# Second attention with the values stationary and the softmax shares spread ahead of them

## The chip, the cores and the metric

The kernel runs on all 8 cores of one Trainium2 chip, each core on one batch row of 256 tokens x 128 channels, with no traffic between cores. The metric is the device time of the slowest core, in microseconds (us). A core has five engines with queues of their own: TensorE (PE, matrix products, with its weight loads PEld), VectorE (DVE), ScalarE (ACT), GpSimd (POOL) and SyncE (SP), which issues the transfers. They wait for one another by semaphores.

## The reference

Four layers, each a residual with a layer norm before and after. The change touches the third one only.

```python
x = x + _layernorm(_L0_attn_ref(_layernorm(x), ...))     # gated delta rule, 16 heads
x = x + _layernorm(_L0_ffn_ref(_layernorm(x), ...))
x = x + _layernorm(_L1_attn_ref(_layernorm(x), ...))     # softmax attention: the second one
x = x + _layernorm(_L1_ffn_ref(_layernorm(x), ...))      # 8 experts, top 2

# _L1_attn_ref: 256 tokens, 128 channels, 16 heads of 64
q, k, v = (einsum('btc,hcd->bhtd', x, W) for W in (Wq, Wk, Wv))
scores = einsum('bhtd,bhsd->bhts', q, k) / 8 + bias      # bias by distance, causal mask
w = softmax(scores)
out = einsum('bhts,bhsd->bhtd', w, v)                    # (token, head x 64)
return out @ Wp + bp
```

All of it is in fp32.

## The kernel before, in words

The work of each engine is one list written out by hand; the order of the calls at the foot of each engine's block is the order of its queue. Products go to eight banks of PSUM (128 partitions x 512 columns). `banks.take` hands them out in turn; `begin` waits on TensorE until the bank's last user has read it, `banks.filled` counts products done, `banks.used` counts readings done. A step moved among TensorE's calls thus also shifts which bank each later step gets.

In the second attention the 256 tokens are two groups g of 128 (the causal mask lets group 0 see one block b of keys, group 1 two), and the 16 heads are eight pairs j, each of two heads of equal parity (`pair(j)`). For a pair:

- `score_two(g, j)` (TensorE, L684) makes the scores of pairs j and j+1, in two halves of the rows;
- `finish(g, j)` (VectorE, L1540) adds the bias and finds the row minimum of the negated scores;
- `exps(g, j)` (ScalarE, L1179) makes the exponentials and their row sums, into one of four buffers `probs`;
- `turn(g, j)` (TensorE, L695) transposes them, `keep(g, j)` (ScalarE, L1188) copies them to `PT`.

For half h of the heads (eight heads, one bank): `values(g, h)` (TensorE, L708) multiplies, for each head, the turned exponentials (stationary, 128 x 128) with the values (moving, 64 columns), so that tokens lie on partitions; `normalise(g, h)` (VectorE, L1551 and L1555) inverts the sums and multiplies them in, per token and head, into `AO`; `attn_turn(g)` transposes `AO` in four blocks per half (TensorE, L341) and ScalarE copies each half to `AOT` (L974). `attn_out(g)` (TensorE, L721 and L726) multiplies `AOT` with Wp, eight products for eight pairs of neighbouring heads, the last four waiting for the second half.

Then come the statistics and the residual (`add_moments`, `add_output`, `norm_moments`, `norm_output`; VectorE L112, L114, L1457, L125, with two small steps of ScalarE at L118 and L120 between) and the experts: `moe_norm` transposes the normed tokens, `moe_logits`, `moe_top`, `moe_ranks` and `moe_gates` make the gates, `moe_experts` the eight products, `moe_mix` (VectorE, L1599 and L1602) their sum. The experts' first steps for group 0 stand among the attention's last steps for group 1.

## Time and profile before

| | us |
|---|---|
| median of 3 runs (169.10 to 169.31) | 169.19 |
| the profiled execution | 169.17 |
| its span on the slowest core, first to last instruction | 167.4 |
| TensorE busy | 130.0 |
| VectorE busy | 98.7 |
| ScalarE busy | 88.2 |
| spans of the eight cores | 166.0 to 167.4 |

Busy times are shares of the whole span; which engine sets the time changes from stage to stage, so the rows below are read by stage. The times of all rows are of the slowest core and count from the span's start. The second attention's products run from about 106 to 152, the experts' from there to the end. A timeline's row merges instructions that follow one another; the start of the next row less its own start is what the block takes in the queue, while its busy time counts the last product's way through the array too.

### The profile page before, as it was taken

Reading aid. Unit: us, or ns where it says so; the run is one execution under the profiler, and the core shown is the slowest. Engines: PE = TensorE matmul, PEld = TensorE weight load, DVE = VectorE, ACT = ScalarE, POOL = GpSimd, SP = SyncE. Lnnn points to the kernel's source line nnn. Section 1 sums busy time; section 2 is a strip of 40 time slices with the busy share of each in tenths; the row PEclk is TensorE's granted clock in tenths of the full one; section 3 lists DMA queues with packets and bytes.
Section 4 is the critical chain, followed back from the end, with each engine's and each line's share of the span. In section 5 each row is a group of like instructions: output and inputs, shape, how many; then the busy total and the mean of one; then the engine's idle time right before and its main releaser. Section 6 shows DMA issues by size and latency. Waiting matters only on the chain.

```text
span 167.4 us, 4316 instructions; the slowest of 8 cores (166.0 to 167.4 us)
## 1 busy us (share of the span) xinstructions
PE 130.0 (78%) x1714; PEld 96.7 (58%) x1714; DVE 98.7 (59%) x293; ACT 88.2 (53%) x267; POOL 45.5 (27%) x43
## 2 busy tenths in 40 slices
PE   0680687999919999999637968997999978997930
PEld 0460641533505689888516967866987768974400
DVE  4378698999999422457951151377345454614883
ACT  4255369996303685134752549179625968522111
POOL 7100649999940993700000000000000001000020
PEclk9999558999995699999995699999999999999695
DMA  4999999803600000000000000000000000000000
GB/s 97 220 297 277 312 293 302 250 21 143 237 0 4 4 4 4 4 0 4 0 0 4 0 0 2 4 2 0 0 4 0 0 4 2 0 0 0 0 21 17
DMA packets 5416, 10.60 MB, mean 63 GB/s; under 512 B 1098, under 2 KB 3732, under 8 KB 5268
## 3 DMA queue, kind: packets, MB, share of 16 engines
q1 hardware_dynamic: 5396, 10.32, 20.5%
q8 instruction: 14, 0.23, 0.6%
q14 instruction: 6, 0.05, 0.1%
HBM read 10.19 MB, written 0.13 MB: 62 GB/s over the span
## 4 chain that ended last, share of the span: by engine, by line
PE 38%; DVE 15%; POOL 12%; ACT 11%; issue 6%; DVEq 0%; POOLq 0%
PE psum L516 7%; PE psum L708 6%; POOL M_tiles L895 5%; POOL yk_yq L904 4%; PE psum L660 4%; ACT yk_yq L1179 3%; PE psum L726 2%; PE psum L643 2%; PE psum L535 2%; PE psum L631 2%; DVE mixed L1602 2%; PE psum L500 2%; DVE yk_yq L1540 2%; PE psum L684 2%; PE psum L610 2%
## 5 line engine op out<-in xcount | busy, mean ns | idle before, releaser
L956 POOL TENSOR_SCALAR x_res<-x_res,shift 128x128 f32<-128x128 f32 x1 | 0.6, 609 | 68.4 <-DVE xn L125 68.4
L427 PE MATMUL psum<-M_tiles,xnT_pad 128*64 128x512 f32 x64 | 17.1, 652 | 1.2 <-POOL M_tiles L895 1.2
L1179 ACT ACTIVATE yk_yq<-yk_yq,least 128x128 f32<-128x128 f32 (+1 forms) x32 | 14.2, 445 | 4.6 <-DVEq L1546 4.5
L1540 DVE CUSTOM_DVE_ANT_0 yk_yq<-psum,BK 128x128 f32<-128x128 f32 (+1 forms) x32 | 10.2, 355 | 5.0 <-PE psum L684 2.7
L1373 DVE TENSOR_TENSOR psum<-psum,D 128x31 f32<-128x31 f32 (+15 forms) x31 | 10.8, 349 | 1.1
L708 PE MATMUL psum<-D,T_tiles 128*128 128x64 f32 x96 | 11.2, 274 | 0.0
L1369 DVE TENSOR_TENSOR D<-D,psum 128x31 f32<-128x31 f32 (+15 forms) x31 | 10.5, 338 | 1.1
L708 PEld LDWEIGHTS psum<-D,T_tiles 128*128 128x128 f32 x96 | 11.0, 192 | 0.0
L895 POOL TENSOR_TENSOR M_tiles<-M_tiles,wqkv 128x1024 f32<-128x1024 f32 x4 | 9.3, 2363 | 0.3 <-POOLq L889 0.3
L516 PE MATMUL psum<-V,D 64*64 64x64 f32 x256 | 9.1, 220 | 0.0
L660 PE MATMUL psum<-xnT_pad,wqkv 128*128 128x128 f32 x64 | 8.2, 280 | 1.2 <-ACT xnT_pad L974 1.2
L427 PEld LDWEIGHTS psum<-M_tiles,xnT_pad 128*64 128x64 f32 x64 | 4.2, 145 | 8.3 <-issue 7.0
L516 PEld LDWEIGHTS psum<-V,D 64*64 64x64 f32 x256 | 8.2, 135 | 1.4 <-issue 1.3
L974 ACT ACTIVATE M_tiles<-psum 128x512 f32<-128x512 f32 x7 | 4.0, 592 | 9.4 <-PE psum L535 5.7
L695 PE MATMUL psum<-ident,yk_yq 128*128 128x128 f32 x48 | 7.0, 276 | 2.0 <-ACT yk_yq L1179 2.0
L393 PE MATMUL psum<-yk_yq 64*32 64x64 f32 x128 | 3.9, 311 | 5.9 <-ACT yk_yq L1013 5.9
L660 PEld LDWEIGHTS psum<-xnT_pad,wqkv 128*128 128x128 f32 x64 | 7.5, 192 | 1.7 <-ACT xnT_pad L974 1.5
L684 PE MATMUL psum<-D 64*128 64x128 f32 x96 | 7.0, 285 | 1.0 <-DVE D L1521 1.0
L1188 ACT ACTIVATE T_tiles<-psum 128x256 f32<-128x256 f32 (+1 forms) x16 | 7.2, 477 | 0.5 <-PE psum L695 0.5
L684 PEld LDWEIGHTS psum<-D 64*128 64x128 f32 x96 | 5.8, 187 | 2.7 <-DVE D L1521 1.3
L1521 DVE COPY D<-psum 128x512 f32<-128x512 f32 x6 | 4.1, 690 | 5.6 <-PE psum L660 5.3
L695 PEld LDWEIGHTS psum<-ident,yk_yq 128*128 128x128 f32 x48 | 5.4, 143 | 3.3 <-issue 3.2
(228 smaller groups left out, 315.8 us busy)
## 6 DMA issues: line engine op xcount, KB each, us to landing
M_tiles<-in_v_taps SPq DMA_DIRECT2D x1, 2048.0 KB, 17.2
BK<-in_distance_rows SPq DMA_DIRECT2D x1, 2048.0 KB, 18.4
wqkv<-in_wv SPq DMA_DIRECT2D x1, 512.0 KB, 11.7
wz<-in_wz SPq DMA_DIRECT2D x1, 512.0 KB, 18.2
win_rep<-in_win_rep SPq DMA_DIRECT2D x1, 512.0 KB
w_out<-in_wout_rep SPq DMA_DIRECT2D x1, 512.0 KB
wout<-in_wout SPq DMA_DIRECT2D x1, 512.0 KB, 18.4
BK<-in_wp SPq DMA_DIRECT2D x1, 512.0 KB, 17.8
```

The lines of the kernel that those rows point to most:

```text
L427: last = nc.tensor.matmul(banks.tile(f"v{C}")[side(s), :], xnT_pad[:, C * SP + tap:(C + 1) * SP + tap], by_half(wv_taps[:, tap, :], s), st ...
L516: last = nc.tensor.matmul(ps(s)[:, own(n, r)], weights(s, n, r), right[side(s), own(n, r)], start=first and (n, r) == OWN_ORDER[0], stop=l ...
L660: last = nc.tensor.matmul(ps[:, j * PART:(j + 1) * PART], w[:, c:c + PART], axT[g][:], start=True, stop=True)
L684: last = nc.tensor.matmul(banks.tile(f"s{g}{i}")[:, c:c + PART], qT[g][at, tile, :], kT[b][at, tile, :], start=True, stop=True)
L695: last = nc.tensor.transpose(ps[:, e * TOKENS + b * PART:e * TOKENS + (b + 1) * PART], probs[j % AHEAD][:, e, c], ident[:])
L708: last = nc.tensor.matmul(ps[:, head(n)], PT[:, m, b * PART:(b + 1) * PART], AV[b][:].rearrange("p j n -> p (j n)")[:, head(m)], start=(b ...
L895: nc.gpsimd.tensor_tensor(wv_taps[:, tap, :], wv_taps[:, tap, :], wqkv[:, 2 * KEYS:], ALU.mult).then_inc(v_scaled, 1)
L1179: last = nc.scalar.activation(piece, piece, ACT.Exp, scale=-1.0, bias=least[j % AHEAD][:, e:e + 1], accum_out=sums[g][:, pair(j).start + 2 ...
L1188: nc.scalar.activation(PT[:, pair(j), cols], banks.tile(f"P{g}{j}")[:] .rearrange("p (e n) -> p e n", e=2)[:, :, cols], ACT.Copy).then_inc ...
L1369: nc.vector.tensor_tensor(part, B_ch[:, r, r + 1:CH].unsqueeze(1).to_broadcast(size), T_ch[:, 0:r + 1, r].unsqueeze(2).to_broadcast(size), ...
L1373: nc.vector.tensor_tensor(below, below, part, ALU.subtract).then_inc(T_steps, 1)
L1540: last = nc.vector.tensor_tensor_reduce(probs[j % AHEAD][:, e, 0:cols], banks.tile(name)[:, e * TOKENS:e * TOKENS + cols], bias[:, pair(j) ...
```

## The change

- `values(g, k)` now works in four quarters k of four heads, with the values stationary (128 x 64) and the turned exponentials moving (128 columns). The result has the channels of two neighbouring heads on the two halves of the partitions and the tokens on columns: it is the turned output already. Two quarters share a bank.
- `invert(g, h)` (VectorE) takes the reciprocals of eight sums and copies each over 64 columns, into a new buffer `spread[h]`; `shares_turned(g, h)` transposes that in four blocks (TensorE) and copies it to `shares` (ScalarE). `normalise(g, h)` multiplies the product's bank with `shares` straight into `AOT`.
- `attn_turn` is gone on TensorE and ScalarE; `attn_out` waits for `normalise`.
- On VectorE `finish(1, 5)` stands ahead of the statistics of attn0 instead of behind them.

The queues before and now, at the places that matter. TensorE, first group, from the transposes of pairs 4 and 5 on, before (L695 is turn, L708 values, L660 queries and keys, L667 the values of the second group):

```order
L695 MATMUL psum<-ident,yk_yq 128x128 x4
L708 MATMUL psum<-D,T_tiles 128x64 x8
L660 MATMUL psum<-xnT_pad,wqkv 128x128 x8
L695 MATMUL psum<-ident,yk_yq 128x128 x4
L708 MATMUL psum<-D,T_tiles 128x64 x8
L667 MATMUL psum<-wz,xnT_pad 128x512 x2
```

and now (L696 is turn, L725 values, L707 the transposes of the spread shares):

```order
L696 MATMUL psum<-ident,yk_yq 128x128 x4
L707 MATMUL psum<-ident,spread 128x128 x4
L725 MATMUL psum<-T_tiles,D 64x128 x8
L661 MATMUL psum<-xnT_pad,wqkv 128x128 x8
L696 MATMUL psum<-ident,yk_yq 128x128 x4
L725 MATMUL psum<-T_tiles,D 64x128 x4
L707 MATMUL psum<-ident,spread 128x128 x4
L725 MATMUL psum<-T_tiles,D 64x128 x4
L668 MATMUL psum<-wz,xnT_pad 128x512 x2
```

The shares are transposed within this stretch, and the products are as many as before, with their two sides exchanged.

TensorE, second group, from the transpose of the experts' tokens (L341, `xn`) to attn_out (L721, L726), before:

```order
L341 MATMUL psum<-ident,xn 128x128
L708 MATMUL psum<-D,T_tiles 128x64 x16
L737 MATMUL psum<-wg,xnT_pad 128x8
L695 MATMUL psum<-ident,yk_yq 128x128 x8
L708 MATMUL psum<-D,T_tiles 128x64 x16
L341 MATMUL psum<-ident,M_tiles 128x128 x8
L721 MATMUL psum<-bp_row,ones 128x128
L726 MATMUL psum<-BK,M_tiles 128x128 x8
```

and now:

```order
L342 MATMUL psum<-ident,xn 128x128
L707 MATMUL psum<-ident,spread 128x128 x4
L725 MATMUL psum<-T_tiles,D 64x128 x16
L750 MATMUL psum<-wg,xnT_pad 128x8
L696 MATMUL psum<-ident,yk_yq 128x128 x8
L725 MATMUL psum<-T_tiles,D 64x128 x8
L707 MATMUL psum<-ident,spread 128x128 x4
L725 MATMUL psum<-T_tiles,D 64x128 x8
L734 MATMUL psum<-bp_row,ones 128x128
L739 MATMUL psum<-BK,M_tiles 128x128 x8
```

Nothing stands between the last block of values and attn_out any more; the second transposes of shares stand ahead of that block.

VectorE, from the statistics of attn0 to the sixth and seventh pair (least1, least2 are the minima of pairs 5 and 6), before:

```order
L112 BN_STATS n_attn_out_stats0<-psum 128x6
L114 BN_AGGR n_attn_out_mv0<-n_attn_out_stats0 128x2
L1457 SCALAR_TENSOR_TENSOR x_res<-psum,n_attn_out_rstd0,x_res 128x128
L1540 ISA yk_yq,least1<-psum,BK 128x256
L1540 ISA least1 128x1
L1540 ISA yk_yq,least1<-psum,BK 128x256
L1540 ISA least1 128x1
L112 BN_STATS n_moe_stats0<-x_res 128x6
L114 BN_AGGR n_moe_mv0<-n_moe_stats0 128x2
L1471 SCALAR_TENSOR_TENSOR shift0<-n_attn_out_mv0,n_attn_out_rstd0,shift0 128x1
L125 TENSOR_SCALAR xn<-x_res,n_moe_mv0,n_moe_rstd0 128x128
L1540 ISA yk_yq,least2<-psum,BK 128x256
```

and now, from the second half of the sixth pair on:

```order
L1559 ISA yk_yq,least1<-psum,BK 128x256
L1559 ISA least1 128x1
L112 BN_STATS n_attn_out_stats0<-psum 128x6
L114 BN_AGGR n_attn_out_mv0<-n_attn_out_stats0 128x2
L1476 SCALAR_TENSOR_TENSOR x_res<-psum,n_attn_out_rstd0,x_res 128x128
L112 BN_STATS n_moe_stats0<-x_res 128x6
L114 BN_AGGR n_moe_mv0<-n_moe_stats0 128x2
L1490 SCALAR_TENSOR_TENSOR shift0<-n_attn_out_mv0,n_attn_out_rstd0,shift0 128x1
L125 TENSOR_SCALAR xn<-x_res,n_moe_mv0,n_moe_rstd0 128x128
L1572 RECIPROCAL recip1<-sums1 128x8
L1575 COPY spread0<-recip1 128x512
L1559 ISA yk_yq,least2<-psum,BK 128x256
```

The sixth pair moved ahead of the statistics, and a reciprocal with its spread now stands ahead of the seventh.

```diff
--- before.py
+++ after.py
@@ -224,7 +224,8 @@
         least = [sb(f"least{i}", [PART, 2]) for i in range(AHEAD)]
         sums, recip = ([sb(f"{n}{g}", [PART, AHEADS]) for g in range(2)] for n in ("sums", "recip"))
         PT = part_of(T_tiles, 0, AHEADS, TOKENS)
-        AO, AOT = ([part_of(M_tiles, (2 * n + g) * AHEADS * AD, AHEADS * AD) for g in range(2)] for n in range(2))
+        spread = [sb(f"spread{h}", [PART, 8 * AD]) for h in range(2)]
+        shares, AOT = ([part_of(M_tiles, (2 * n + g) * AHEADS * AD, AHEADS * AD) for g in range(2)] for n in range(2))
         row_max, row_sum = ([sb(f"{n}{g}", [PART, 1]) for g in range(2)] for n in ("row_max", "row_sum"))
         prob, rank, chosen, gates = ([sb(f"{n}{g}", [PART, EXPERTS]) for g in range(2)]
                                      for n in ("prob", "rank", "chosen", "gates"))
@@ -258,7 +259,7 @@
         delta_out, shifted = sem("delta_out"), sem("shifted")
         ffn_prep, w2_scaled, bias_row, f_normed = sem("ffn_prep"), sem("w2_scaled"), sem("bias_row"), sem("f_normed")
         bias_masked = sem("bias_masked")
-        a_normed, scored, exped, recips = sem("a_normed"), sem("scored"), sem("exped"), sem("recips")
+        a_normed, scored, exped, recips, spreads = sem("a_normed"), sem("scored"), sem("exped"), sem("recips"), sem("spread_shares")
         m_normed, gating, m_exped, mixing = sem("m_normed"), sem("gating"), sem("m_exped"), sem("mixing")
         first_out, stored = sem("first_group_out"), sem("stored")
 
@@ -696,24 +697,36 @@
                                                        probs[j % AHEAD][:, e, c], ident[:])
                     last.then_inc(banks.filled(f"P{g}{j}"), 1)
 
-                def values(g, h):
-                    ps = begin(f"pv{g}{h}")
+                def shares_turned(g, h):
+                    ps = begin(f"oT{g}{h}")
+                    pe.wait_ge(spreads, 2 * g + h + 1)
+                    for i in range(4):
+                        at = slice(i * PART, (i + 1) * PART)
+                        last = nc.tensor.transpose(ps[:, at], spread[h][:, at], ident[:])
+                    last.then_inc(banks.filled(f"oT{g}{h}"), 1)
+                def values(g, k):
+                    h = k // 2
+                    if k % 2 == 0:
+                        begin(f"pv{g}{h}")
                     for b in range(g + 1):
                         pe.wait_ge(*banks.used_at(f"av{b}{h}"))
-                    for n in range(8):
-                        m = 8 * h + n
-                        if n % 4 < 2:
-                            pe.wait_ge(*banks.used_at(f"P{g}{2 * (m // 4) + m % 2}"))
+                    for j in (2 * k, 2 * k + 1):
+                        pe.wait_ge(*banks.used_at(f"P{g}{j}"))
+                    for tile in (2 * k, 2 * k + 1):
+                        at = slice(tile % 4 * PART, (tile % 4 + 1) * PART)
                         for b in range(g + 1):
-                            last = nc.tensor.matmul(ps[:, head(n)], PT[:, m, b * PART:(b + 1) * PART],
-                                                    AV[b][:].rearrange("p j n -> p (j n)")[:, head(m)],
-                                                    start=(b == 0), stop=(b == g))
-                    last.then_inc(banks.filled(f"pv{g}{h}"), 1)
-
-                def attn_turn(g):
-                    for i in range(2):
-                        pe.wait_ge(*banks.used_at(f"pv{g}{i}"))
-                        transposed(f"oT{g}{i}", AO[g][:, half(i)], 4)
+                            for e in range(2):
+                                m = 2 * tile + e
+                                last = nc.tensor.matmul(banks.tile(f"pv{g}{h}")[e * AD:(e + 1) * AD, at],
+                                                        AV[b][:].rearrange("p j n -> p (j n)")[:, head(m)],
+                                                        PT[:, m, b * PART:(b + 1) * PART], start=(b == 0), stop=(b == g))
+                    if k % 2 == 1:
+                        last.then_inc(banks.filled(f"pv{g}{h}"), 1)
 
                 def attn_out(g):
                     pe.wait_ge(in_wp, 16)
@@ -721,7 +734,7 @@
                     nc.tensor.matmul(ps[:, 0:WIDTH], ones[:], bp_row[:], start=True, stop=False)
                     for c in range(8):
                         if c % 4 == 0:
-                            pe.wait_ge(*banks.used_at(f"oT{g}{c // 4}"))
+                            pe.wait_ge(*banks.used_at(f"pv{g}{c // 4}"))
                         at = slice(c * PART, (c + 1) * PART)
                         last = nc.tensor.matmul(ps[:, 0:WIDTH], AOT[g][:, at], wp[:, at], start=False, stop=(c == 7))
                     last.then_inc(banks.filled(f"attn{g}"), 1)
@@ -780,16 +793,19 @@
                 queries_keys(1, 0)
                 turn(0, 4)
                 turn(0, 5)
+                shares_turned(0, 0)
                 values(0, 0)
+                values(0, 1)
                 queries_keys(1, 1)
                 turn(0, 6)
                 turn(0, 7)
-                values(0, 1)
+                values(0, 2)
+                shares_turned(0, 1)
+                values(0, 3)
                 attn_values(1)
 
                 score_two(1, 0)
                 score_two(1, 2)
-                attn_turn(0)
                 turn(1, 0)
                 turn(1, 1)
                 score_two(1, 4)
@@ -800,12 +816,15 @@
                 turn(1, 4)
                 turn(1, 5)
                 moe_norm(0)
+                shares_turned(1, 0)
                 values(1, 0)
+                values(1, 1)
                 moe_logits(0)
                 turn(1, 6)
                 turn(1, 7)
-                values(1, 1)
-                attn_turn(1)
+                values(1, 2)
+                shares_turned(1, 1)
+                values(1, 3)
                 attn_out(1)
                 moe_experts(0)
                 moe_gates(0)
@@ -1189,8 +1208,8 @@
                                          .rearrange("p (e n) -> p e n", e=2)[:, :, cols], ACT.Copy
                                          ).then_inc(banks.used(f"P{g}{j}"), 1)
 
-                def attn_turn(g, i):
-                    evacuate(f"oT{g}{i}", AOT[g][:, half(i)])
+                def shares_turned(g, h):
+                    evacuate(f"oT{g}{h}", shares[g][:, half(h)])
 
                 def moe_exp(g):
                     act.wait_ge(*banks.used_at(f"logits{g}"))
@@ -1236,16 +1255,16 @@
                 queries(1, 0)
                 keep(0, 4)
                 keep(0, 5)
+                shares_turned(0, 0)
                 queries(1, 1)
                 keep(0, 6)
                 keep(0, 7)
+                shares_turned(0, 1)
                 attn_values(1)
 
                 exps(1, 0)
                 exps(1, 1)
                 exps(1, 2)
-                attn_turn(0, 0)
-                attn_turn(0, 1)
                 exps(1, 3)
                 keep(1, 0)
                 exps(1, 4)
@@ -1261,10 +1280,10 @@
                 keep_norm("mT", 0)
                 keep(1, 5)
                 moe_exp(0)
+                shares_turned(1, 0)
                 keep(1, 6)
                 keep(1, 7)
-                attn_turn(1, 0)
-                attn_turn(1, 1)
+                shares_turned(1, 1)
                 norm_ao.run_root(act, 1)
                 norm_m.run_root(act, 1)
                 moe_gates(0)
@@ -1545,15 +1564,22 @@
                     dve.wait_ge(*banks.used_at(name))
                     dve.sem_inc(scored)
 
-                def normalise(g, h):
+                def invert(g, h):
                     dve.wait_ge(exped, PAIRS * g + 4 * h + 4)
+                    if g == 1:
+                        dve.wait_ge(*banks.filled_at(f"oT0{h}"))
                     heads = slice(8 * h, 8 * h + 8)
                     nc.vector.reciprocal(recip[g][:, heads], sums[g][:, heads]).then_inc(recips, 1)
+                    dve.wait_ge(recips, 2 * g + h + 1)
+                    nc.vector.tensor_copy(heads_of(spread[h][:]), recip[g][:, heads].unsqueeze(2)
+                                          .to_broadcast([PART, 8, AD])).then_inc(spreads, 1)
+                def normalise(g, h):
                     name = f"pv{g}{h}"
-                    dve.wait_ge(recips, 2 * g + h + 1)
+                    dve.wait_ge(*banks.used_at(f"oT{g}{h}"))
                     dve.wait_ge(*banks.filled_at(name))
-                    nc.vector.tensor_tensor(heads_of(AO[g][:, half(h)]), heads_of(banks.tile(name)[:]),
-                                            recip[g][:, heads].unsqueeze(2).to_broadcast([PART, 8, AD]), ALU.mult
+                    nc.vector.tensor_tensor(AOT[g][:, half(h)], banks.tile(name)[:], shares[g][:, half(h)], ALU.mult
                                             ).then_inc(banks.used(name), 1)
 
                 steps = [0]
@@ -1648,8 +1674,10 @@
                 attn_values(0)
                 for j in range(AHEAD, PAIRS):
                     finish(0, j)
+                invert(0, 0)
                 keys(1, 0)
                 normalise(0, 0)
+                invert(0, 1)
                 keys(1, 1)
                 normalise(0, 1)
                 attn_values(1)
@@ -1657,15 +1685,17 @@
                 for j in range(AHEAD):
                     finish(1, j)
                 finish(1, 4)
+                finish(1, 5)
                 add_moments(norm_ao, 0, "attn0")
                 add_output(norm_ao, 0, "attn0", res_attn)
-                finish(1, 5)
                 norm_moments(norm_m, 0, res_attn, norm_ao)
                 norm_output(norm_m, 0, m_normed)
+                invert(1, 0)
                 finish(1, 6)
                 finish(1, 7)
                 moe_top(0)
                 normalise(1, 0)
+                invert(1, 1)
                 moe_ranks(0)
                 moe_gates(0)
                 normalise(1, 1)
```

## Rows read from the trace of the kernel before

**Rows 1.** The page: TensorE's busy tenths and granted clock, 40 slices.

```profile
PE   0680687999919999999637968997999978997930
...
PEclk9999558999995699999995699999999999999695
```

**Rows 2.** Stages (us): us, busy us of PE, PEld, DVE, ACT, POOL, then PEclk, DMA.

```profile
118.20:126.10 7.90, 7.90 (x62) 6.66 (x60) 3.67 (x7) 2.96 (x10) 0.00 (x0) 1.00 0.01 2
...
139.20:148.00 8.80, 8.75 (x77) 8.60 (x78) 4.11 (x20) 4.87 (x15) 0.61 (x1) 1.00 0.00 1
```

**Rows 3.** Timeline of TensorE: start us, us, line, operation, records.

```profile
118.43 1.90 PE L708 MATMUL psum<-D,T_tiles 128*128 128x64 f32 x16
120.16 2.00 PE L660 MATMUL psum<-xnT_pad,wqkv 128*128 128x128 f32 x16
122.00 0.60 PE L695 MATMUL psum<-ident,yk_yq 128*128 128x128 f32 x4
122.44 1.90 PE L708 MATMUL psum<-D,T_tiles 128*128 128x64 f32 x16
124.17 1.94 PE L667 MATMUL psum<-wz,xnT_pad 128*128 128x512 f32 x4
126.03 2.06 PE L684 MATMUL psum<-D 64*128 64x128 f32 x32
...
135.28 1.16 PE L684 MATMUL psum<-D 64*128 64x128 f32 x16
136.38 0.66 PE L695 MATMUL psum<-ident,yk_yq 128*128 128x128 f32 x4
...
149.46 0.48 PE L721 MATMUL psum<-bp_row,ones 1*128 1x128 f32 x2
```

**Rows 4.** Timeline of TensorE, first attention: products in two column halves.

```profile
40.88 1.94 PE L427 MATMUL psum<-M_tiles,xnT_pad 128*64 128x512 f32 x8
42.74 2.08 PE L452 MATMUL psum<-yk_yq 64*64 64x64 f32 x64
```

**Rows 5.** Chain of waits: start us, us, engine and line, instructions.

```profile
137.18 1.09 ACT yk_yq L1179 x4
...
138.80 0.36 DVE xn L125
...
151.97 0.31 DVE n_attn_out_stats L112
...
165.18 0.29 DVE x_res L1628
```

**Rows 6.** Timeline of VectorE, second group.

```profile
132.47 0.42 DVE L1540 CUSTOM_DVE_ANT_0 yk_yq<-psum,BK 128x256 f32<-128x256 f32 x1
...
139.06 0.42 DVE L1540 CUSTOM_DVE_ANT_0 yk_yq<-psum,BK 128x256 f32<-128x256 f32 x1
...
143.61 0.17 DVE L1570 TENSOR_REDUCE row_max<-psum 128x1 f32<-128x8 f32 x1 [2.75 <-PE psum L737]
...
144.19 0.69 DVE L1555 TENSOR_TENSOR M_tiles<-psum,recip 128x512 f32<-128x512 f32 x1
...
146.42 0.20 DVE L1551 RECIPROCAL recip<-sums 128x8 f32<-128x8 f32 x1
```

**Rows 7.** Timeline of ScalarE, second group.

```profile
135.50 0.58 ACT L1188 ACTIVATE T_tiles<-psum 128x512 f32<-128x512 f32 x1
...
142.86 0.26 ACT L974 ACTIVATE xnT_pad<-psum 128x128 f32<-128x128 f32 x1
...
144.08 0.21 ACT L1197 ACTIVATE prob<-lead 128x8 f32<-128x8 f32 x1 [0.47 <-DVE lead L1571]
...
148.51 0.60 ACT L974 ACTIVATE M_tiles<-psum 128x512 f32<-128x512 f32 x1 [3.25 <-PE psum L341]
```

**Rows 8.** VectorE's instructions by line and form: busy us, mean ns.

```profile
L1614 DVE TENSOR_TENSOR mixed<-mixed 128x128 f32<-128x128 f32 x2 | 0.6, 291 | 0.1
...
L1623 DVE TENSOR_SCALAR x_res<-x_res,shift 128x128 f32<-128x128 f32 x1 | 0.3, 253 | 0.0
```

## The prediction

> **What bounds the kernel now.** Times are microseconds from the start of the profiled execution of before; a TensorE product in fp32 leaves two records, so "x16" is eight products; a transpose leaves one. I read the page's slices first. TensorE is at 9 in most of them, and its clock shows 9 (full, 2.4 GHz) except in pairs of slices at 5 and 6 that follow slices in which TensorE was at 0, 1 or 3, and in slices 38 and 40 [rows 1]. The whole stretch that is changed, 118 to 152, runs at full clock. Then the stages: from 118.2 to 126.1 TensorE is busy 7.90 of 7.90, from 139.2 to 148.0 8.75 of 8.80 [rows 2]; there it is the bound. Between them the chain of waits passes through ScalarE's exponentials and the second group's statistics: the sixth pair's exponentials start only at 137.18, and the normalised tokens for the experts at 138.80 [rows 5]. The last product of the attention's output reaches VectorE at 151.97; from there to the end of the last addition, 165.18 + 0.29 = 165.47, the chain is 13.50 of mostly VectorE work [rows 5] that the change leaves in the same order. So I follow one number: how much earlier than 151.97 the statistics of attn1 can start. What lies around the chain: the span is 167.4 and the execution 169.17, which is 0.02 under the median of the runs, 169.19.
>
> **Price of the new products.** The old one has 128 stationary columns and 64 moving ones. A block of eight starts at 118.43 and the next instruction at 120.16: 1.73, or 0.216 each; eight products with 128 moving columns take 122.00 - 120.16 = 1.84, 0.23 each [rows 3]. Half the columns are thus worth almost nothing in the old form. The new form has 64 stationary and 128 moving columns, and two heads go to the two halves of the bank's partitions, one behind the other. No row shows this at 128 columns. The nearest one does with 512: four such products, two pairs, take 42.74 - 40.88 = 1.86, 0.93 a pair [rows 4], and two full-width products with 512 columns take 126.03 - 124.17 = 1.86, 0.93 each [rows 3]. So a pair costs what one full-width product costs, and at 128 columns I take 0.23 a pair. Changing between halves and full width may cost something: with 64 rows, 16 products are busy 2.06 and eight 1.16, a slope of 0.90 for eight, but the eight last 136.38 - 135.28 = 1.10 up to the next instruction [rows 3]: 0.20 for entering and leaving. Rows 4 with such a change on one side leave at most a few hundredths. I take 0.13 a block, bounds 0 and 0.20. Bounds of a pair: 0.21 (the same slope, 0.90 for four pairs, rounded down) and 0.46 (no overlap at all). A block of four pairs is then 4 x 0.23 + 0.13 = 1.05, one of two pairs 0.59.
>
> The trace has the pairs of 512 columns at the price of one. Against this edit stands a rule of the Trainium skill (TensorE: Matmul & The Clock Gate, part 3): a weight load overlaps a running product only if their row groups differ, and here both halves use all rows. By that rule alone a pair would cost nearly two products, which at 512 columns the trace does not bear out; at 128 columns, where the loads weigh four times as much, it is my first rival. The page also puts a weight load at columns / 1.2 ns whatever the rows, 53 ns instead of 107 for the new form, which speaks for the edit.
>
> **First group, 118.43 to 124.17 (5.74, TensorE-bound).** Out: two blocks of 1.73. In: four transposes of spread shares twice, 122.44 - 122.00 = 0.44 each time, and blocks of 1.05, 0.59 and 0.59. Unchanged: 1.84 of queries and keys and 0.44 of transposes. New sum 0.44 + 1.05 + 1.84 + 0.44 + 0.59 + 0.44 + 0.59 = 5.39, gain 0.35 [rows 3]. The old transposes of this group's output, behind the scores at 128, go: TensorE waits there for ScalarE's exponentials anyway, so that is worth nothing. What is added on VectorE (reciprocal and copy, below) lies in its idle time: it is busy 3.67 of 7.90 in this stage [rows 2]. Without that cover, a late spread would hold queries_keys(1, 1) behind it.
>
> **Second group: where the sixth pair's scores go.** Up to the statistics of attn0 everything moves by that 0.35. In the kernel before, finish(1, 5) stood behind these statistics and ScalarE started its exponentials at 137.18. Now it follows finish(1, 4), whose second half started at 132.47 and took 0.42 [rows 6], so that it is over at 132.54; with 0.25 of turnover and 0.8 of its own it is done at 133.6. ScalarE reaches the exponentials when it has copied turned pair 1: 135.50 + 0.58, less 0.35, is 135.73 [rows 7], so they start 1.45 earlier than 137.18, and nothing of the statistics waits for finish(1, 5), as these come at 134.2. The root for the experts' norm is right behind the exponentials on ScalarE (1.62 from 137.18 to 138.80 [rows 5]), so xn comes at 137.35, 1.45 earlier than 138.80. What is late next is VectorE itself: behind xn it now does invert(1, 0), a reciprocal (0.20, L1551 in rows 6) and the spread of eight values over 512 columns.
>
> The spread has no row. Bounds: 0.69, the 512-column instruction that reads PSUM [rows 6], and 0.35, half of that, for a source that is read once and within SBUF. Two-source and one-source instructions within SBUF take 0.291 and 0.253 at 128 columns [rows 8]; four times this difference of 0.038 off 0.69 gives 0.53, which I take. (The Trainium skill, VectorE: DVE Perf Modes, has fp32 copies within SBUF at two elements a cycle, which as an estimate is 512 / 2 / 0.96 GHz = 0.27 and a start-up; the sum by it would be some 0.3 shorter, since two such copies lie on the path.) With 0.05 of turnover twice, an invert is 0.20 + 0.53 + 0.10 = 0.83.
>
> So finish(1, 6), which starts 139.06 - 138.80 = 0.26 behind xn [rows 5, 6], starts at 137.35 + 0.26 + 0.83 = 138.44, 0.62 earlier than before. Of 1.45 won, 0.83 is given back. Scores, exponentials and copies of pairs 6 and 7 follow it at their old distances, and with them the copy of the experts' turned tokens on ScalarE, 142.86 - 0.62 = 142.24 [rows 7]. TensorE is not late for it: transposes of the shares from 138.3 to 138.75, two pairs of heads to 139.8, the next two behind the copy of turned pair 3 until about 141.8. Here the price of the products is hidden behind ScalarE; the 2 x 0.216 x 16 of the old blocks was not. The logits' maximum is at 143.61 - 0.62 = 142.99 [rows 6].
>
> **The end of the second group.** ScalarE has the probabilities at 144.08 - 0.62 = 143.46, 0.11 later it starts the copy of the first turned shares, 0.60 [rows 7], done at 144.17. The multiplication normalise(1, 0) needs them: 144.2 to 144.9 (0.69 [rows 6]; before it stood there at 144.19 too). Behind it waits, on VectorE, invert(1, 1): 145.7. TensorE has done turns 6 and 7 and the third quarter of the values by 144.6 and waits 1.1 for these shares. That is the added wait that counts: behind it are four transposes 0.44, the last two pairs of heads (four pairs of products) 1.05, then attn_out, from 149.46 to 151.97, 2.51 [rows 3, 5]: 145.7 + 0.44 + 1.05 + 2.51 = 149.7. The old end, products, multiplication, transposes of the output, a copy on ScalarE of 0.60 [rows 7], goes: the last multiplication comes behind the gates of VectorE, which last from 144.88 to 146.42, 1.54 [rows 6], here 145.7 to 147.25, and is over at 147.95, while attn_out, started at 147.2, wants the second half only after its bias and four products, half of 2.51, at 148.4. If that cover of 0.45 goes, it costs what is over.
>
> **Sum.** 151.97 - 149.7 = 2.27 earlier; nothing behind changes. 169.17 - 2.27 = 166.9. By bounds: spread 0.35 each gives 0.36 more, 166.5; spread 0.69 gives 167.2; turnover 0.20 a block costs 4 x 0.07, 167.2; pair at 0.21 and turnover 0 give 0.4 + 0.2 more, 166.3. The likeliest's own range is 166.1 to 167.7.
>
> **Rivals.** (1) The column halves do not run together at 128 columns: a pair costs 0.46. For it: the rule above, and that old products with half the columns are hardly cheaper [rows 3], so weight loads do bind there. Against: rows 4. First group: eight pairs x 0.23 = 1.84 more, so 0.35 won becomes 1.49 lost; the last block loses 4 x 0.23 = 0.92. Then 2.27 - 1.84 - 0.92 = -0.49, 169.7, slower. It decides from a pair of 0.42 on. 5 in 100. (2) They overlap in part, a pair at 0.33: 0.8 and 0.4 are lost, 2.27 - 1.2 = 1.07, 168.1. For it: a switch of array shape costs up to 0.20 in rows 3, and there are six blocks more of it. 10 in 100. (3) The clock falls. TensorE's waits grow between 137 and 146: by my count it works about half of that stretch, where before it was at 8.75 of 8.80. For it: slices with TensorE at 0 to 3 are followed by a 5, and slice 38 shows a 6 behind slices of 9 and 7; against it: slice 33, at 7, has no fall behind it [rows 1]. At 1.2 GHz the last 0.44 + 1.05 + 2.51 = 4.0 become 8.0: 169.17 - 2.27 + 4.0 = 170.9, slower; it decides when over 2.3 of these 4.0 are run at half clock. 6 in 100. (4) The change does its work in part: the sixth pair moved gives nothing because ScalarE is held by the root of attn0, as its queue is in order. Then xn is only 0.35 early, invert costs 0.83, and logits come 0.48 late; 149.7 + 1.1 = 150.8, 168.0. Against: the exponentials' queue place is the same, only their input is earlier. 4 in 100. (5) The copies run at the skill's rate and the shape change is free: 166.3; within my own range.
>
> **Chances.** Forecast with its own range 75 in 100, rivals as said, the rest (waits on banks taken in another order, another core being the slowest) spread over both sides. A difference of 0.2% is 0.34, about what a measurement of this kernel can tell from no change. Faster: 0.75 + 0.10 + 0.04 and little more, 0.89; slower: 0.05 + 0.06 less those in which the clock falls for a short time, 0.08; the same 0.03. The range takes in (2), (4) and a faster copy with cheap products: 165.9 to 168.2; it leaves out the two slow rivals and a tail below.
>
> **What would show it.** Right: the pair of new products at 0.21 to 0.27 in the timeline of TensorE; the first-group values of both heads start 0.2 to 0.5 earlier at the second group's scores; the exponentials of pair 5 near 135.7; xn near 137.4; a wait of TensorE of about 1 for the spread shares ahead of the last block; no transposes between the last multiplication and attn_out; attn1's statistics near 149.7, and 13.5 behind them. Wrong: a pair above 0.33, a slice of PEclk at 5 or 6 between 137 and 150, a spread of more than 0.7, or a new wait of VectorE for ScalarE's copy of shares that moves the maximum of the logits.

## The result

The changed kernel took 168.35 us in the median of 13 executions, the kernel before 169.31 beside it: a ratio of 0.9919, 95% interval 0.9894 to 0.9944, so 1.4 us faster (the medians alone are 0.96 apart). The forecast, 166.9, is a ratio of 0.9866, outside that interval, and 168.35 lies just outside the forecast's own range of 165.9 to 168.2. The profiled execution took 167.14 (span 165.4) and shows nearly what was forecast; most others did not run like it. With the seven executions of the first experiment, the times lie in two heaps: 166.84 to 167.14 (5 of 19) and 168.25 to 168.79 (14 of 19). In some executions TensorE runs at about 0.8 of its clock on several cores, and as nearly all executions of e5 to e12 are of this kind (medians 171.4 to 179.5, beside 183.4 and 183.9 of the kernel before), such cores are left out throughout and whole times are read only where all eight cores kept the usual clock.

First the profiled execution, by the marks used ahead. From the statistics of the second feed-forward output (VectorE, group 1, 107.42 in the kernel before) I call A the time to attn0's statistics, B from there to attn1's, C from there to the end of the last addition. All eight cores of a kernel agree within 0.05 in each where the clock of TensorE stays full in A and B.

| | A | B | C | sum |
|---|---|---|---|---|
| before (107.42, 134.52, 151.97, 165.47) | 27.10 | 17.45 | 13.50 | 58.05 |
| after, slowest core (107.64, 134.78, 149.93, 163.43) | 27.14 | 15.15 | 13.50 | 55.79 |

2.26 fewer; forecast were 2.27. The chain of waits of after, start, us, what (the rows that answer to [rows 5]):

```profile
136.35 0.99 ACT yk_yq L1198 x4
...
145.28 0.44 DVE spread L1575
...
146.48 1.02 PE psum L725 x16
...
147.91 2.00 PE psum L739 x16
149.93 0.31 DVE n_attn_out_stats L112
...
163.14 0.29 DVE x_res L1654
```

The exponentials of the sixth pair stand in the chain from 136.35 (on ScalarE from 136.25) instead of 137.18; the last block of values is followed by attn_out at once. TensorE's timeline of after (start, us, line, x records; the rows that answer to [rows 3]):

```profile
118.21 0.60 PE L696 MATMUL psum<-ident,yk_yq 128*128 128x128 f32 x4
118.65 0.60 PE L707 MATMUL psum<-ident,spread 128*128 128x128 f32 x4
119.18 1.09 PE L725 MATMUL psum<-T_tiles,D 128*64 128x128 f32 x16
120.20 2.05 PE L661 MATMUL psum<-xnT_pad,wqkv 128*128 128x128 f32 x16
122.09 0.60 PE L696 MATMUL psum<-ident,yk_yq 128*128 128x128 f32 x4
122.62 0.66 PE L725 MATMUL psum<-T_tiles,D 128*64 128x128 f32 x8
123.21 0.66 PE L707 MATMUL psum<-ident,spread 128*128 128x128 f32 x4
123.80 0.66 PE L725 MATMUL psum<-T_tiles,D 128*64 128x128 f32 x8
124.38 1.98 PE L668 MATMUL psum<-wz,xnT_pad 128*128 128x512 f32 x4
126.30 2.06 PE L685 MATMUL psum<-D 64*128 64x128 f32 x32
129.60 0.63 PE L696 MATMUL psum<-ident,yk_yq 128*128 128x128 f32 x4 [1.24 <-ACT yk_yq L1198]
130.63 0.63 PE L696 MATMUL psum<-ident,yk_yq 128*128 128x128 f32 x4 [0.41 <-ACT yk_yq L1198]
...
145.85 0.63 PE L707 MATMUL psum<-ident,spread 128*128 128x128 f32 x4 [0.69 <-DVE spread L1575]
146.41 1.09 PE L725 MATMUL psum<-T_tiles,D 128*64 128x128 f32 x16
```

A block of four pairs takes 120.20 - 119.18 = 1.02. Look also at 129.60: TensorE waits 1.24 there for ScalarE's exponentials. The kernel before had its eight transposes of the output in that place, and a wait of 0.23:

```profile
128.02 1.09 PE L341 MATMUL psum<-ident,M_tiles 128*128 128x128 f32 x8
129.34 0.63 PE L695 MATMUL psum<-ident,yk_yq 128*128 128x128 f32 x4 [0.23 <-ACT yk_yq L1179]
```

VectorE's timeline of after has the spread, which no row ahead could price, with its neighbours:

```profile
137.86 0.35 DVE L125 TENSOR_SCALAR xn<-x_res,n_moe_mv,n_moe_rstd 128x128 f32<-128x128 f32 x1 [0.78 <-ACT n_moe_rstd L120]
138.12 0.20 DVE L1572 RECIPROCAL recip<-sums 128x8 f32<-128x8 f32 x1
138.35 0.43 DVE L1575 COPY spread<-recip 128x512 f32<-128x512 f32 x1
138.69 0.42 DVE L1559 CUSTOM_DVE_ANT_0 yk_yq<-psum,BK 128x256 f32<-128x256 f32 x1
```

The spread is busy 0.43 and holds the queue for 138.69 - 138.35 = 0.34; with its reciprocal 0.57.

### The profile page after: what moved, and what is told of

Read it like the earlier page. It is cut to its first block, busy times and chain, and to the rows that moved or that the text cites. A ratio compares the mean times of both kernels' runs of the same rounds, so it can differ in the third digit from the quotient of the medians.

```text
span 165.4 us, 4329 instructions; the slowest of 8 cores (163.8 to 165.4 us)
## 1 busy us (share of the span) xinstructions
PE 123.9 (75%) x1714; PEld 91.2 (55%) x1714; DVE 100.5 (61%) x297; ACT 88.2 (53%) x267; POOL 45.8 (28%) x43
## 4 chain that ended last, share of the span: by engine, by line
PE 35%; DVE 15%; ACT 13%; POOL 13%; issue 7%; DVEq 0%; POOLq 0%
PE psum L517 7%; POOL M_tiles L914 5%; ACT yk_yq L1198 4%; POOL yk_yq L923 4%; PE psum L661 4%; PE psum L725 3%; PE psum L739 2%; PE psum L644 2%; PE psum L536 2%; PE psum L632 2%; DVE mixed L1628 2%; PE psum L501 2%; PE psum L685 2%; DVE yk_yq L1559 2%; PE psum L611 1%
## 5 line engine op out<-in xcount | busy, mean ns | idle before, releaser
L696 PE MATMUL psum<-ident,yk_yq 128*128 128x128 f32 x48 | 7.0, 276 | 1.8 <-ACT yk_yq L1198 1.8
L1324 DVE SCALAR_TENSOR_TENSOR yk_yq<-psum,small,yk_yq 128x255 f32<-128x255 f32 (+2 forms) x12 | 4.9, 473 | 4.2 <-ACT yk_yq L1001 4.0
L350 PE MATMUL psum<-xnT_pad,wqkv 128*128 128x256 f32 x16 | 6.7, 590 | 0.9 <-ACT xnT_pad L993 0.9
L1178 ACT ACTIVATE T_tiles<-psum,ffn_shift,ffn_cols 128x128 f32<-128x128 f32 x16 | 6.0, 464 | 2.4 <-PE psum L632 2.4
L725 PE MATMUL psum<-T_tiles,D 128*64 128x128 f32 x96 | 6.8, 280 | 0.7 <-ACT T_tiles L1207 0.7
```

Of the source, the lines that this page charges most:

```text
L696: last = nc.tensor.transpose(ps[:, e * TOKENS + b * PART:e * TOKENS + (b + 1) * PART], probs[j % AHEAD][:, e, c], ident[:])
L725: last = nc.tensor.matmul(banks.tile(f"pv{g}{h}")[e * AD:(e + 1) * AD, at], AV[b][:].rearrange("p j n -> p (j n)")[:, head(m)], PT[:, m, b ...
```

## The experiments

There are twelve runs, of eight kernels besides the changed one: e9, e10 and e12 repeat e5, e7 and e8 on another chip. From e5 to e12 I read A, B and C of single cores. The changed kernel as it is was not run on the two chips of e5 to e12.

**The changed kernel again.** No edit.

> The changed kernel as it is, for the spread of its times: 13 executions gave 166.9 to 168.8, most of them near 168.4, while the profiled one took 167.14. Theory A: the change wins 2.3 us on every core (attn1's statistics 2.3 earlier after the same start), and where an execution takes 168.3 some cores ran at a mean granted clock near 0.90 and 166.6 us, having lost the clock once more, in the stretch that now has waits of TensorE (137 to 150). Rival B: such a core lost it longer in a stretch ahead of the change, as it can before too. If an execution with a core of 0.90 is profiled, A shows a digit of 5 or 6 between 137 and 150 and a later attn1 alone, B shows a later start of the second attention (ffn_out statistics of group 1 after 107.7).

Measured: 168.32, ratio 0.9914 (0.9875 to 0.9952); five executions at 168.26 to 168.59, two at 166.84 and 166.94. This time one of the upper heap was profiled. Three of its cores (0, 4 and 6) ran at a mean clock of 0.90, and their clocks fell once more. The page's clock row of its slowest core, and the span and clock of two cores:

```profile
PEclk9999558799996999999975999999999559999975
```

```profile
core 3: 164.3 us, clock 0.931
core 4: 166.9 us, clock 0.900
```

The new fall is in slices 32 and 33 (about 129 to 138), ahead of the stretch in which I had looked for it, inside A. The timeline of core 4 (the second attention started at 106.29 there, early):

```profile
124.94 2.06 PE L685 MATMUL psum<-D 64*128 64x128 f32 x32
128.24 0.63 PE L696 MATMUL psum<-ident,yk_yq 128*128 128x128 f32 x4 [1.24 <-ACT yk_yq L1198]
129.28 0.63 PE L696 MATMUL psum<-ident,yk_yq 128*128 128x128 f32 x4 [0.41 <-ACT yk_yq L1198]
129.83 1.95 PE L685 MATMUL psum<-D 64*128 64x128 f32 x16
131.71 0.79 PE L734 MATMUL psum<-bp_row,ones 1*128 1x128 f32 x2
132.43 3.78 PE L739 MATMUL psum<-BK,M_tiles 128*128 128x128 f32 x16
```

Right behind the two waits of 1.24 and 0.41 the scores take 1.95 instead of 1.16 and attn_out 3.78 instead of 2.05; from 131.9 to 136.0 the granted clock is 0.50. A is 29.96 there (106.29 to 136.25), 29.80 on cores 0 and 6, 27.13 to 27.14 on the five others; B is 15.14 on all. Theory A is right that a new fall does it and wrong in its stretch, rival B is wrong, as the second attention starts early on these cores. The kernel before shows no fall in these slices on any of its eight profiled cores.

The spans and clocks of all executions tie the two heaps to such cores. Of the 152 cores in the 19 executions 31 span 166.2 to 167.1, at clocks of 0.90 to 0.91: one to four in each of the 14 executions of the upper heap, none in the five of the lower. No other core spans more than 165.9.

**The sixth pair alone, and all but the sixth pair.**

```diff
                 finish(1, 4)
+                finish(1, 5)
                 add_moments(norm_ao, 0, "attn0")
                 add_output(norm_ao, 0, "attn0", res_attn)
-                finish(1, 5)
```

in the kernel before (e2), and the reverse in the changed one (e3).

> The kernel before with the sixth pair's scores alone moved ahead of attn0's statistics. Theory A (the parts add up): statistics of attn0 to the experts' normed tokens 3.1 us instead of 4.28, and as TensorE is then the bound, the end moves by that: 1.2 us faster, about 168.0. Rival B: the copies of turned pairs on ScalarE hold the old products, and less than 0.6 arrives at the end.

> The changed kernel with the sixth pair's scores put back behind attn0's statistics. Theory A: it loses the 1.2 us again, so 1.1 us faster than before, about 168.1 in executions without a core that lost the clock once more. Rival B: the new form has slack at this place because TensorE waits for ScalarE, and it stays within 0.5 of the changed kernel.

Measured: e2 168.19, ratio 0.9931 (0.9899 to 0.9962), A 27.09 to 27.10, B 16.23 to 16.24, 1.21 fewer than 17.45, so that all of it arrives at the end. e3 169.56, ratio 1.0005 (0.998 to 1.0031), B 16.35, 1.20 more than 15.15; its ten executions are two at 168.13 and 168.28 and eight at 169.3 to 170.0. On cores that keep their clock the two parts add up, as theory A had it for both: 1.21 + 1.10 = 2.31. Over the executions they do not. By the ratios the one line gives 1.2 us of the 1.4, and the stationary values with the spread shares, all that is left of the change, give nothing measurable; the best executions of e3 (168.13 and 168.28) are some 1.0 under the kernel before, the other eight are not.

**The inverts ahead.** In the changed kernel, VectorE:

```diff
                 norm_output(norm_m, 0, m_normed)
-                invert(1, 0)
                 finish(1, 6)
+                invert(1, 0)
                 finish(1, 7)
+                invert(1, 1)
                 moe_top(0)
                 normalise(1, 0)
-                invert(1, 1)
```

> The changed kernel with invert(1, 0) between the scores of pairs 6 and 7 and invert(1, 1) right behind pair 7, ahead of moe_top. Theory: finish(1, 6) is reached 0.57 earlier, exponentials and copies follow; logits are then bound by the products at some 0.6 earlier; TensorE no longer waits 0.69 for the spread ahead of the last block. attn1's statistics about 1.4 us earlier than in the changed kernel, 165.7 us. Rival: the last block then waits for ScalarE's copy of the turned pair 7 and only 0.6 is won.

Measured: 167.45, ratio 0.9875 (0.9838 to 0.9912); one execution at 165.88, five at 167.39 to 167.69. B is 14.10 to 14.12 on seven cores, 1.04 fewer than 15.15, between theory and rival: the waits for a spread ahead of the last block are gone, and the logits come only 0.3 earlier in B, as TensorE now stands 1.47 for the first spread. The clock falls in A as in e1 on cores 2 and 5 (A 30.0 and 30.1), and in B on core 1 (B 15.72).

**Something in the wait.** The changed kernel, TensorE, with eight transposes of the identity into the bank that turn(1, 0) takes next; nobody reads them.

```diff
                 score_two(1, 0)
                 score_two(1, 2)
+                idle_transposes(8)
                 turn(1, 0)
```

> The changed kernel with eight transposes of the identity between the second group's first scores and turn(1, 0), where the kernel before had the transposes of the first group's output; their result is read by nobody. Theory A (the clock falls because this wait grew from 0.2 to 1.2 us, and what was there before held it): no core shows a digit of 5 or 6 in slices 31 to 36, no execution at 168.3, median near 167.0, 1.3 us below the changed kernel's. Rival B (the falls come from the cheaper products' lower load in the whole stretch): falls in some cores and a median near 168.3 as before. Undisturbed cores are equal to the changed kernel's in both.

> The same kernel as e5_filler (the changed kernel with eight idle transposes in the wait behind the first scores), as that chip gave one clean execution only, 166.88, with no fall of the clock in slices 31 to 36 on any core. Theory A: all executions near 167.0, none at 168.3, and none of the eight cores with a 5 or 6 there. Rival B: part of them at 168.3 as for the changed kernel.

Measured: one execution in twelve with all cores at the usual clock, 166.88. The twelve profiled cores at that clock (eight of e5, four of e9) have A at 27.12 to 27.14 and no fall in slices 31 to 36. TensorE's timeline of one of them (core 5 of e5):

```profile
125.70 2.06 PE L685 MATMUL psum<-D 64*128 64x128 f32 x32
127.68 1.09 PE L737 MATMUL psum<-ident 128*128 128x128 f32 x8
129.00 0.63 PE L696 MATMUL psum<-ident,yk_yq 128*128 128x128 f32 x4 [0.22 <-ACT yk_yq L1207]
130.03 0.63 PE L696 MATMUL psum<-ident,yk_yq 128*128 128x128 f32 x4 [0.40 <-ACT yk_yq L1207]
130.59 1.16 PE L685 MATMUL psum<-D 64*128 64x128 f32 x16
```

The wait of 1.24 is 0.22, and B stays 15.14: work that computes nothing costs nothing there. The twelve cores alone don't show that it takes the falls away, as the eight profiled first (after) have none either, without it. The spans do: the twelve executions have 56 cores at the usual clock, and none of them spans more than 165.9, where 31 of 152 span 166.2 or more without the idle transposes. It is not the chip, as far as e6 below tells: on the chip of e5, with the wait open, four of its 24 cores at the usual clock span 166.8 to 167.1 and the other 20 up to 165.9. Theory A is right, but for the median, which these chips could not give.

**The wait opened in the kernel before.** `attn_turn(0)` behind `score_two(1, 4)` on TensorE, its copies behind `keep(1, 0)` on ScalarE; products and everything else as before.

```diff
-                attn_turn(0)
                 turn(1, 0)
                 turn(1, 1)
                 score_two(1, 4)
+                attn_turn(0)
```

> The kernel before with attn_turn(0) taken out of the wait behind the first scores and put behind score_two(1, 4), its copies behind keep(1, 0). Theory A (this wait alone brings the clock down): the wait opens to about 1.1, some cores show a 5 or 6 in slices 31 to 36, and the median is 1 to 2 above what the undisturbed cores would give. Without a fall the edit costs up to 0.9 for the transposes now on the path. Rival B: no falls, as the products of before are long enough: 169.5 to 170.1.

> The same kernel as e8_turn_late (the kernel before, its eight transposes taken out of the wait behind the first scores, which then is 1.24). Theory A: without a fall 0.9 more than before, 170.1; with one of the first kind (core 5 of e8, half clock in slices 31 and 32) 171 to 172; so executions spread from 170 to 172 where those of before lie within 169.0 to 169.5. Rival B: one value near 170.1, and the falls of e8 belonged to its chip.

Measured: A is 28.12 without a fall, 1.02 more than 27.10 (forecast up to 0.9). Core 5 of e8 and core 4 of e12, which started at 105.96 and 105.91, fell in it, A 29.72; core 0 of e8, from 105.91 too, did not. Core 5 of e8:

```profile
124.57 2.06 PE L684 MATMUL psum<-D 64*128 64x128 f32 x32
127.87 0.63 PE L695 MATMUL psum<-ident,yk_yq 128*128 128x128 f32 x4 [1.24 <-ACT yk_yq L1179]
128.91 0.63 PE L695 MATMUL psum<-ident,yk_yq 128*128 128x128 f32 x4 [0.41 <-ACT yk_yq L1179]
129.46 1.98 PE L684 MATMUL psum<-D 64*128 64x128 f32 x16
131.37 1.88 PE L341 MATMUL psum<-ident,M_tiles 128*128 128x128 f32 x8
```

The same two waits, and a fall behind them with the old products too. It is shorter than in e1: the eight transposes take 1.88 instead of 1.09, attn_out is at full clock again, and the core loses 1.6. So the new form of the products is not needed for the fall. Two of twelve cores are few; over all traces, of the 52 cores at the usual clock whose kernel leaves this wait open (after, e1, e3, e4, e6, e8, e12) seven fell in A, and of the 40 whose kernel fills it (before, e2, e5, e7, e9, e10, e11) none. (Two more cores of e8 fell in B, behind waits of 0.78 and 0.53 near 136 and 138, and lost 8.5 us; the old blocks stand there and take 5.60 instead of 3.76. The kernel before has single cores of 176.2 and 177.5 at clocks of 0.86 and 0.85 as well, of which there is no trace, so this fall may not be due to the edit.) The only whole time with all cores at the usual clock is 170.70; the spread of whole times forecast for e12 could not be read.

**The halves apart.** In `values(g, k)` the loop over e goes outermost, so that four products (second group) or two (first group) for the upper half precede those for the lower one.

```diff
+                    for e in range(2):
                         for tile in (2 * k, 2 * k + 1):
                             for b in range(g + 1):
-                                for e in range(2):
                                 ...
```

> The changed kernel with the products of a quarter in another order: all of the upper half of the partitions first, then all of the lower half, so that neighbours want the same half of the array. Theory A (two neighbours run side by side only if they want different halves): a block of four pairs takes about 2.0 instead of 1.02, ffn_out statistics to attn0's 28.9 instead of 27.1, attn0's to attn1's 16.1 or more instead of 15.1, the whole 2.8 slower than the changed kernel, about 170. Rival B (the narrow stationary side alone makes them cheap): unchanged, 1.0 a block.

Measured: A 27.19 to 27.20, B 15.62 to 15.64 on all eight cores; the one execution with all cores at the usual clock 167.82. TensorE's timeline of core 5:

```profile
118.70 1.15 PE L725 MATMUL psum<-T_tiles,D 128*64 128x128 f32 x16
119.78 2.05 PE L661 MATMUL psum<-xnT_pad,wqkv 128*128 128x128 f32 x16
...
145.98 1.58 PE L725 MATMUL psum<-T_tiles,D 128*64 128x128 f32 x16
147.49 0.48 PE L734 MATMUL psum<-bp_row,ones 1*128 1x128 f32 x2
```

With runs of two for one half (first group) a block takes 1.08, with runs of four (second group) 1.51, alternating 1.02. Both theories fall: alternating is worth 0.49 a block of four pairs in the second group and 0.06 in the first, and even without it products with 64 stationary columns take 1.51 / 8 = 0.19 each, where full-width ones with as many moving columns take 0.23 and the old form 0.22. Expected 2.8 slower, measured about 0.5.

**The values of the first group in the wait.** On top of e4, TensorE (ScalarE's copy goes behind `exps(1, 2)`, VectorE's `normalise(0, 1)` behind `finish(1, 3)`):

```diff
                 turn(0, 7)
-                values(0, 2)
-                shares_turned(0, 1)
-                values(0, 3)
                 attn_values(1)
                 score_two(1, 0)
                 score_two(1, 2)
+                values(0, 2)
+                shares_turned(0, 1)
+                values(0, 3)
                 turn(1, 0)
```

and (e11) besides that

```diff
-                shares_turned(1, 0)
                 values(1, 0)
+                shares_turned(1, 0)
                 values(1, 1)
```

> The kernel with the inverts ahead, and with values(0, 2), the second transposes of shares and values(0, 3) moved behind the second group's first scores, where TensorE waits 1.24 for exponentials; copy and multiplication follow on ScalarE (behind exps(1, 2)) and VectorE (behind finish(1, 3)). Theory A: the first scores come 1.77 earlier, the wait is filled, ffn_out statistics to attn0's 25.4 instead of 27.1, and the clock does not fall: 164.0 to 164.4. Rival B: the moved products push turn(1, 0) and turn(1, 1), and ScalarE's added copy the exponentials, so only 1.2 arrives, 164.7.

> The same kernel as e7_values_late. Undisturbed cores had attn0's statistics 25.2 after ffn_out's (27.1 in the changed kernel) and the whole 1.95 below the inverts ahead alone. Theory A: 164.0 where no core loses the clock, 165.5 where one loses it behind the wait of 1.48 that TensorE now has for the first shares of the second group, as core 1 did there (its block of eight pairs took 3.55 instead of 1.97). Rival B: no such pairs of times, one value near 164.5.

> The kernel of e7_values_late with shares_turned(1, 0) on TensorE moved behind values(1, 0), which does not need it. Theory A: values(1, 0) fills the wait of 1.48, which becomes two of 0.3 to 0.6; logits 0.2 to 0.3 earlier, then bound by ScalarE's copy; no falls of the clock behind it; 163.8 to 164.1 in all executions. Rival B: the copies of pairs 2 and 3 are late anyway, so the time of undisturbed cores is that of e7 and only the falls go.

Measured for e7 and e10: A is 25.17 to 25.18 on six cores, 1.96 fewer than 27.13 (theory A of e7: 25.4), and none of the six fell in it. B is 14.12 on one of them and 15.72 to 15.75 on five, which fell behind the wait for the first spread, now 1.48. Core 1 of e7:

```profile
134.57 0.33 PE L342 MATMUL psum<-ident,xn 128*128 128x128 f32 x1 [0.16 <-DVE xn L125]
136.38 0.63 PE L707 MATMUL psum<-ident,spread 128*128 128x128 f32 x4 [1.48 <-DVE spread L1575]
136.93 3.55 PE L725 MATMUL psum<-T_tiles,D 128*64 128x128 f32 x32
```

The only whole times with all cores at the usual clock are 165.50, 166.18 and 166.19, over the 164.0 to 164.4 forecast for e7; e10's forecast of 165.5 with a fall is met by the first and missed by 0.7 in its own two. In e11 the six cores at the usual clock have A 25.17 to 25.18 and B 14.09 to 14.10, and none fell. Core 2 of e11:

```profile
134.63 0.33 PE L342 MATMUL psum<-ident,xn 128*128 128x128 f32 x1 [0.15 <-DVE xn L125]
134.89 1.09 PE L725 MATMUL psum<-T_tiles,D 128*64 128x128 f32 x16
136.43 0.63 PE L707 MATMUL psum<-ident,spread 128*128 128x128 f32 x4 [0.45 <-DVE spread L1575]
137.07 1.09 PE L725 MATMUL psum<-T_tiles,D 128*64 128x128 f32 x16
```

The wait of 1.48 is one of 0.45 here, and the block is not at half clock. B is no shorter than the 14.12 of e7 without a fall but for 0.03, as the rival said: only the falls went. These six cores span 160.7 to 162.3, where the eight of the kernel before span 166.0 to 167.4: A, B and C together are 52.8 instead of 58.05. No execution of e11 had all cores at the usual clock (170.95 to 171.97), so its whole time is not measured. The longest of these spans and the 1.7 that lie around one give 164.0; over all executions one core of the 18 at the usual clock spans 163.0, which would give 164.7.

## Why the prediction was right or wrong

**Which chain sets the end, and by how much it shortens where the clock stays: right.** 2.26 on the profiled core for 2.27, with C unchanged at 13.50, though two of the terms below were off and cancelled.

**The products: right.** Forecast 0.23 a pair and 0.13 a block. Measured 1.02 for four pairs and, in e4, 1.91 for eight (TensorE's blocks of the second group merged): 0.22 a pair, 0.13 a block. Rival (1), 0.46 a pair, did not occur, and even the halves apart took 0.38 for two. The Trainium skill's rule that loads overlap only for different row groups (TensorE: Matmul & The Clock Gate, part 3), which speaks for that rival, is not borne out by these rows. Its rule that a load's time goes by the stationary columns (the same page, LDWEIGHTS) agrees with the direction of e6: 0.19 for 64 columns against 0.23 for 128.

**First group: wrong.** Forecast 0.35 earlier, measured 0.04 later in A. The stretch forecast at 5.39 took 124.38 - 118.65 = 5.73, nearly the old 5.74. The blocks were sized right; the terms beside them were not. Full-width transposes ahead of or between half-width blocks take 0.53, 0.53 and 0.59 instead of 0.44 each: 0.33 in sum. The price of a change of shape falls on the full-width neighbours too, and I had it on the block alone.

**The old transposes of the output "worth nothing": wrong, the step that failed.** As time on the path they were worth nothing. As work in a wait they held TensorE's clock. They went, the wait became 1.24 where it had been 0.23, and some cores that came early to it lost the clock: A went from 27.13 to 29.8 or 30.0. It is shown from both sides, by putting idle work there (e5, e9: none of 56 cores by their spans, against 31 of 152) and, on two cores only, by opening the same wait in the kernel before (e8, e12). My rival (3) named the clock, but looked between 137 and 150, gave it 6 in 100 and a price of 4.0. The fall occurs in 14 of 19 executions by their spans. It costs 2.83 on core 4 of e1 (29.96 less 27.13), and 1.4 of that remain in the time, as this core started at 106.29, 1.35 ahead of the slowest one of the execution without a fall (107.64). An execution with a fall keeps about 0.9 of the 2.3, and over both heaps 1.4 are left: not a loss, but the forecast missed.

**Sixth pair: right, as the larger half.** Statistics to xn 3.08, forecast 3.18, before 4.28. Alone it gives 1.21 (e2).

**The spread: too dear.** Forecast 0.83 with its reciprocal, measured 0.57: 0.34 for the copy, just under the lower bound of 0.35. The Trainium skill (VectorE: DVE Perf Modes, Mode 2×_2P) has two elements a cycle for such a copy, as an estimate 0.27 and a start-up, and the trace agrees with 0.34. So finish(1, 6) came 0.83 behind xn instead of 1.09. The second one gained nothing: from its reciprocal at 145.05 to the transposes at 145.85 it took 0.80, as forecast. From attn0's statistics to attn1's the chain was 15.15 instead of 149.7 - 134.17 = 15.53: 0.26 shorter by the first spread, 0.10 up to xn, 0.10 from finish(1, 6) to the last transposes of shares, 0.04 in the last block and attn_out, and 0.12 longer in these transposes (0.56 instead of 0.44). These 0.38 stood against the 0.39 missed in the first group, and that the sum came out at 2.27 is luck.

**The last multiplication hidden behind attn_out's first half: right.** attn_out starts at 147.43 right behind the values and its statistics start at 149.93: 2.50 for 2.51.

What stays open: what makes one core of the same kernel fall and another not. Those that fell in A in e1 had started the second attention at 106.0 to 106.3, but two others that started at 106.05 and 106.07 (core 7 of e1, core 0 of the profiled execution) did not. The clock rows give a hint. On all seven that fell in A the digit for about 82 to 87 (slice 21) is 6 to 8, where most others show a 9 and fall a slice later. Of the cores with the wait open 15 have such an early fall, and seven of these fell again in A; of those with the wait filled seven have it (before and e2), and none fell in A. None of the eight cores of the first profile has it, nor any of the twelve of e5 and e9. So where the clock's falls ahead of the second attention lie seems to matter, which no experiment varied, and that the first profile met a fast execution was chance.

## What to carry to other kernels

Before taking work of TensorE out of a wait as free, look at what the wait becomes and what stands behind it: here eight hidden transposes held a clock worth 2.7 us and more on the cores that lose it. Move work that the path needs into such a wait instead (e7, e11), or test with idle work whether the wait matters (e5). And undo a change part by part, also when it wins: one moved line gave 1.2 us of 1.4, and the large part gave its 1.1 only on cores that kept their clock.

## What the runs showed of the hardware

Waits of 1.24 and 0.41 with 0.63 of transposes between them are followed by a granted clock of one half (0.50) on seven of 52 cores, though TensorE was busy before (11.00 of 11.0 us from 116 to 127 on core 4 of e1). A single wait of 1.47 to 1.49 is followed by it on six of 14 (one of eight in e4, five of six in e7 and e10). Exchanging the two sides of an fp32 product with 64 columns on one of them took two products from 0.43 to 0.48 (1.73 for eight, 3.52 and 3.81 for 16) to 0.22, alternating between the two halves of the output's partitions; without alternating it is 0.38 in runs of four. A full-width block costs 0.09 more ahead of a half-width one, 0.05 or 0.06 more behind one (1.89 for 1.84, 1.92 for 1.86) and 0.15 more between two.
